# A new order of the calls on four engines in a two-layer sequence kernel, and exponentials that carry their own wait

### What does this kernel compute?

```python
x = x + gated_recurrence(layernorm(x))     # block-diagonal gates, h = a*h + x scan
x = x + lut_ffn(layernorm(x))              # w = lut[idx], 16 entries; silu(gate)*up, 688 wide
x = x + channel_attention(layernorm(x))    # softmax over (q^T k), 256x256 per sequence
x = x + ternary_ffn(layernorm(x))          # weights quantised to scale*{-1,0,1} by groups of 64,
                                           # silu(gate)*up, 1024 wide, then rms_norm, then down
```

### Which lines change?

The calls stay the same in number and in what they compute; their order on GpSimd, ScalarE, VectorE and TensorE is new. One call changes its form: the softmax exponential of ScalarE waits for the bias in the instruction itself, in both halves, where a wait of its own stood ahead of the first half. The diff has some 860 lines; its core:

```diff
             def s_exp(b, e):
-                if e == 0:
-                    act.wait_ge(s_bi, b + 1)
                 s.activation(p_e[b][:, e, :], bank[S_BANK[b]][:, e * D:(e + 1) * D], ACT.Exp, scale=SM_SCALE,
-                             bias=sc_bi[:, b, e:e + 1], accum_out=sc_den[:, b, e:e + 1]).then_inc(s_e, 1)
+                             bias=sc_bi[:, b, e:e + 1], accum_out=sc_den[:, b, e:e + 1])._wait_ge(s_bi, b + 1).then_inc(s_e, 1)
...
 GpSimd, the end
             t_sum_up(6, 0)
-            t_pow(0)
...
             t_sum_up(6, 1)
+            t_pow(0)
             t_pow(1)
...
 TensorE, gates and recurrence among the lookups
+            gate(1, 1)
             lookup(4, 0)
+            turn_back(0)
+            ternary_sum(0, 0)
+            gate(0, 1)
+            ternary_sum(0, 1)
             lookup(4, 1)
-            ternary_sum(0, 0)
-            turn_back(0)
             lookup(4, 2)
-            gate(0, 1)
             lookup(4, 3)
-            gate(1, 1)
...
 TensorE, scores of sequence 0
             qk_product(0)
-            ternary_sum(2, 1)
             qk_product(1)
-            f_up(5, 1)
-            f_down(2, 1)
-            scores(0)
-            f_down(3, 1)
             f_down(4, 1)
             f_down(5, 1)
+            scores(0)
             ternary_sum(3, 0)
             values(0)
+            ternary_sum(3, 1)
             weighted(0)
...
 TensorE, scores of sequence 1
             qk_product(3)
-            ternary_sum(4, 0)
+            ln_turn(4, 0)
+            ternary_sum(4, 1)
+            scores(1)
+            ln_turn(4, 1)
             values(1)
-            scores(1)
-            ln_turn(4, 0)
-            ln_turn(4, 1)
-            ternary_sum(4, 1)
             t_up(0, 0)
+            weighted(1)
             t_up(1, 0)
-            weighted(1)
...
 TensorE, the last stage
             t_up(6, 0)
-            ln_turn(4, 2)
+            t_up(0, 1)
             t_down(2, 0)
-            ln_turn(4, 3)
+            t_up(1, 1)
+            t_up(2, 1)
+            t_up(7, 0)
+            t_up(3, 1)
+            t_up(4, 1)
+            t_down(0, 1)
+            t_down(1, 1)
+            t_up(5, 1)
+            t_down(2, 1)
             t_down(3, 0)
```

More of the change, by code:

```diff
@@ L385, in _ @@
             head_mask()
+            spread_rows()
             gate_blocks()
@@ L406, in _ @@
             load_ternary(5)
+            ln_pow(4, 1)
+            ln_shift(4, 1)
             t_sum_up(1, 0)
             t_sum_up(2, 0)
-            ln_pow(4, 1)
             t_sum_up(3, 0)
-            ln_shift(4, 1)
             t_sum_up(4, 0)
-            t_sum_up(5, 0)
-            t_sum_up(6, 0)
-            t_pow(0)
             t_sum_up(1, 1)
             t_sum_up(2, 1)
+            t_sum_up(5, 0)
             t_sum_up(3, 1)
+            t_sum_up(6, 0)
             t_sum_up(4, 1)
@@ L532, in _ @@
             softplus(2)
+            lookup_high(0)
             ln_norm_odd(1, 0)
-            lookup_high(0)
             ln_copy(1, 0)
             gate_tanh(1, 0, 0)
+            decay_square(0, 0)
+            decay(0, 0)
+            lookup_high(1)
             gate_tanh(0, 0, 0)
-            decay_square(0, 0)
             gate_tanh(1, 1, 0)
-            lookup_high(1)
+            gate_tanh(0, 1, 0)
+            decay(1, 0)
             decay_square(1, 0)
+            lookup_high(2)
             ln_norm_odd(1, 1)
-            gate_tanh(0, 1, 0)
-            decay(0, 0)
             multiplier(0)
-            lookup_high(2)
-            decay(1, 0)
+            ln_copy(1, 1)
             ternary_abs(0)
+            gate_tanh(1, 0, 1)
+            ternary_mean(0, 0)
             lookup_high(3)
-            ln_copy(1, 1)
-            ternary_mean(0, 0)
+            ternary_abs(1)
+            ternary_mean(0, 1)
+            decay_square(0, 1)
+            gate_tanh(1, 1, 1)
+            lookup_high(4)
+            decay_square(1, 1)
+            ternary_mean(1, 0)
+            ln_norm_odd(2, 0)
             gate_tanh(0, 0, 1)
+            decay(0, 1)
+            ln_copy(2, 0)
             gate_tanh(0, 1, 1)
[L554 to L560, removed]
             lookup_high(5)
             decay(1, 1)
-            decay_square(1, 1)
-            ln_copy(2, 0)
-            ternary_mean(0, 1)
+            multiplier(1)
             lookup_high(6)
-            multiplier(1)
             f_silu(0, 0)
             f_silu(1, 0)
-            lookup_high(7)
-            lookup_high(8)
-            ternary_mean(1, 0)
+            f_silu(2, 0)
             f_high(0, 0)
             f_high(1, 0)
-            f_silu(2, 0)
+            lookup_high(7)
+            f_silu(3, 0)
+            ternary_mean(1, 1)
             f_high(2, 0)
-            f_silu(3, 0)
             f_high(3, 0)
+            ln_norm_odd(2, 1)
             f_silu(4, 0)
-            ln_norm_odd(2, 1)
-            f_high(4, 0)
             ln_copy(2, 1)
             f_silu(5, 0)
+            f_high(4, 0)
+            lookup_high(8)
             f_high(5, 0)
-            ternary_out(0)
             f_silu(0, 1)
@@ L588, in _ @@
             f_silu(1, 1)
-            ternary_mean(1, 1)
+            ternary_out(0)
             f_high(1, 1)
             f_silu(2, 1)
+            f_silu(3, 1)
+            f_high(2, 1)
+            f_silu(4, 1)
+            ternary_abs(2)
             ln_norm_odd(3, 0)
[L593 to L596, removed]
+            f_high(3, 1)
+            f_high(4, 1)
+            ternary_mean(2, 0)
             ln_copy(3, 0)
-            f_high(3, 1)
-            ternary_mean(2, 0)
-            f_high(4, 1)
+            f_silu(5, 1)
+            ternary_mean(2, 1)
             ternary_out(1)
+            f_high(5, 1)
             qk_even(0)
-            ternary_mean(2, 1)
-            f_silu(5, 1)
-            f_high(5, 1)
             ternary_abs(3)
@@ L608, in _ @@
             s_exp(0, 1)
-            ternary_out(2)
-            v_copy(0)
             ternary_mean(3, 0)
             ln_norm_odd(3, 1)
+            ternary_mean(3, 1)
+            v_copy(0)
             pb_copy(0)
             ln_copy(3, 1)
-            ternary_mean(3, 1)
+            ternary_out(2)
             ternary_abs(4)
+            ternary_mean(4, 0)
             qk_even(1)
-            ternary_mean(4, 0)
+            ternary_mean(4, 1)
             ln_norm_odd(4, 0)
-            v_copy(1)
             ternary_out(3)
@@ L624, in _ @@
             s_exp(1, 1)
-            ternary_mean(4, 1)
             t_silu(0, 0)
+            v_copy(1)
+            t_high(0, 0)
+            pb_copy(1)
+            ternary_abs(5)
+            t_square(0, 0)
             t_silu(1, 0)
-            ternary_abs(5)
-            pb_copy(1)
-            t_high(0, 0)
+            ternary_out(4)
+            t_silu(2, 0)
             t_high(1, 0)
-            t_silu(2, 0)
-            t_square(0, 0)
+            ternary_mean(5, 0)
+            t_silu(3, 0)
             t_square(1, 0)
-            ternary_mean(5, 0)
-            ternary_out(4)
-            ternary_mean(5, 1)
[L638 to L642, removed]
+            t_high(2, 0)
+            ln_norm_odd(4, 1)
+            t_square(2, 0)
+            t_silu(4, 0)
+            ln_copy(4, 1)
+            t_square(3, 0)
+            t_square(4, 0)
+            ternary_mean(5, 1)
             t_high(3, 0)
             t_high(4, 0)
-            t_square(4, 0)
-            ln_norm_odd(4, 1)
             t_silu(5, 0)
+            t_silu(0, 1)
+            t_square(0, 1)
+            t_silu(1, 1)
+            t_high(0, 1)
+            t_high(5, 0)
+            t_silu(2, 1)
             t_silu(6, 0)
-            ln_copy(4, 1)
             t_square(5, 0)
-            t_high(5, 0)
+            t_high(1, 1)
+            t_high(2, 1)
+            t_square(1, 1)
+            t_silu(3, 1)
+            t_square(2, 1)
+            t_silu(4, 1)
+            t_square(3, 1)
+            t_silu(7, 0)
+            t_high(3, 1)
+            t_square(6, 0)
             t_high(6, 0)
-            t_square(6, 0)
-            t_silu(7, 0)
-            t_silu(0, 1)
+            t_silu(5, 1)
+            t_square(4, 1)
             t_square(7, 0)
@@ L658, in _ @@
             ternary_out(5)
[L659 to L671, removed]
             t_high(4, 1)
-            t_square(4, 1)
+            t_silu(6, 1)
+            t_square(5, 1)
             t_high(5, 1)
-            t_square(5, 1)
-            t_silu(6, 1)
+            t_high(6, 1)
             t_silu(7, 1)
             t_square(6, 1)
-            t_high(6, 1)
             t_square(7, 1)
@@ L899, in _ @@
             clear_blank()
-            entries()
[L901 to L906, removed]
+            table_parts()
+            groups()
+            table_spread(0)
+            gate_bias()
+            softplus(0)
+            table_spread(1)
+            softplus(1)
+            softplus(2)
+            softplus(3)
+            table_spread(2)
+            softplus(4)
+            entries()
```

(287 more changed lines are left out.)

10 lines of the change are left out of this document (4 added, 6 removed).

### What did one profiled run look like?

The page is one execution under the profiler, slowest core; times in us unless marked ns, Lnnn a source line. Parts: engine busy times, 40 slices in busy tenths (PEclk is TensorE's granted clock), DMA queues, the critical chain, the costliest instruction groups (busy, mean ns, idle before and its releaser), DMA issues.

```text
span 126.8 us, 2767 instructions; the slowest of 8 cores (125.7 to 126.8 us)
## 1 busy us (share of the span) xinstructions
PE 117.0 (92%) x1014; PEld 85.8 (68%) x1014; DVE 106.3 (84%) x267; ACT 79.9 (63%) x164; POOL 31.1 (25%) x59
## 2 busy tenths in 40 slices
PE   4999999689899999999999998999699998999990
PEld 1333544145358469998994886747498887899990
DVE  3679999999999999996994997198499999975832
ACT  4100959995979544726588449824898858686720
POOL 6705350000400002201401005006101394244620
PEclk9999999999999999999999999999999999999999
DMA  2898899935000000004102206100600000000022
GB/s 29 177 311 280 278 260 171 275 147 165 5 3 0 5 0 0 0 5 61 25 0 41 47 0 68 15 0 0 84 2 0 5 0 0 0 3 5 0 83 83
DMA packets 5293, 8.34 MB, mean 66 GB/s; under 512 B 544, under 2 KB 3616, under 8 KB 5280
## 3 DMA queue, kind: packets, MB, share of 16 engines
q1 hardware_dynamic: 3648, 6.59, 17.4%
q0 software_dynamic: 1632, 1.57, 9.4%
HBM read 9.21 MB, written 0.52 MB: 77 GB/s over the span
## 4 chain that ended last, share of the span: by engine, by line
PE 73%; DVE 15%; ACT 5%; issue 3%; POOL 2%; DVEq 0%; POOLq 0%; ACTq 0%
PE bank L1156 45%; PE bank L1193 16%; PE bank L1182 6%; PE bank L1173 3%; DVE th_lo L887 2%; DVE f_sh L884 2%; PE bank L1315 1%; DVE mask L792 1%; DVE q_a L860 1%; PE bank L1246 1%; DVE q_a L852 1%; POOL ln_rs L368 1%; DVE q_a L856 1%; ACT p_e L506 1%; DVE p_n L880 1%
## 5 line engine op out<-in xcount | busy, mean ns | idle before, releaser
L1193 PE MATMUL bank<-mask,table 128*32 128x512 bf16 (+1 forms) x432 | 25.1, 369 | 1.5 <-DVE fw_lo L799 1.0
L792 DVE TENSOR_SCALAR mask<-idx,entry 128x2048 bf16<-128x2048 int16 (+1 forms) x36 | 24.4, 713 | 0.8 <-DMA idx<-gu_idx 0.8
L368 POOL TENSOR_TENSOR ln_rs<-ln_ve,minus_half 128x2 f32<-128x2 f32 x8 | 8.8, 1103 | 47.3 <-DVE ln_ve L772 47.3
L1193 PEld LDWEIGHTS bank<-mask,table 128*32 128x32 bf16 x432 | 9.9, 96 | 14.4 <-DVE mask L792 4.7
L1156 PE MATMUL bank<-n_hi,tw 128*128 128x256 f32 x64 | 16.6, 296 | 1.9 <-DVE n_lo L782 1.5
L1156 PE MATMUL bank<-n_lo,tw 128*128 128x256 f32 x64 | 15.7, 283 | 0.0
L1156 PEld LDWEIGHTS bank<-n_hi,tw 128*128 128x128 f32 x64 | 12.2, 191 | 2.9 <-DVE n_lo L782 2.1
L1156 PE MATMUL bank<-n_hi,fw_hi 128*128 128x256 f32 x44 | 13.3, 303 | 0.0
L377 POOL TENSOR_TENSOR t_acc<-t_acc,t_sq 128x256 f32<-128x256 f32 x12 | 9.2, 764 | 15.9 <-ACT t_sq L528 15.4
L1156 PE MATMUL bank<-n_lo,fw_hi 128*128 128x256 f32 x44 | 12.5, 283 | 0.0
L1156 PE MATMUL bank<-n_hi,fw_lo 128*128 128x256 f32 x44 | 12.4, 283 | 0.0
(11 more groups left out here) (134 smaller groups left out, 290.4 us busy)
## 6 DMA issues: line engine op xcount, KB each, us to landing
idx<-gu_idx SPq DMA_DIRECT2D x4, 512.0 KB, 8.7
idx<-dn_idx SPq DMA_DIRECT2D x3, 512.0 KB, 4.2
q_b<-w_gu POOLq DMA_DIRECT2D x4, 256.0 KB, 6.1
idx<-gr_idx SPq DMA_DIRECT2D x2, 384.0 KB, 6.7
xr<-L_attn_x SPq DMA_DIRECT2D x2, 256.0 KB, 8.1
q_b<-w_pr POOLq DMA_DIRECT2D x2, 256.0 KB, 4.1
out<-xr SPq DMA_DIRECT2D x4, 128.0 KB, 1.7
qkw<-L_attn_Wq SPq DMA_DIRECT2D x1, 256.0 KB, 4.7
```

The costliest lines, as they stand in the source:

```text
L368: g.tensor_tensor(rs[k][:, tiles(b)], ve[k][:, tiles(b)], minus_half[:], ALU.pow)._wait_ge(ln_ve[k], b + 1).then_inc(ln_rs[k], 1)
L792: ins = v.tensor_scalar(mask[n % MR][:, :, 0:w], idx[l % IR][:, 0:4 * w].rearrange("p (j w) -> p j w", w=w), entry[:, e:e + 1], None, ALU. ...
L1193: last = mm(lookup_bank(l)[j * QUAD:(j + 1) * QUAD, :], table[:, e, k, :], mask[n % MR][:, j, 0:w], start=(e, k) == (0, 0), stop=(e, k) == ...
```

### How fast was the old version?

| what | value |
|---|---|
| time, median of 3 runs | 128.4 us (128.38 to 139.12) |
| profiled execution, its own time | 128.43 us |
| span of its slowest core | 126.8 us |
| TensorE matmul busy | 117.0 us (92%) |
| VectorE busy | 106.3 us (84%) |
| ScalarE busy | 79.9 us (63%) |
| GpSimd busy | 31.1 us (25%) |
| granted TensorE clock, by core | 0.997 to 1.0 |

### Did it help?

The edit saved 0.57% of the run time.

The changed kernel takes 127.97 us, the kernel before 128.75 us, medians of 20 runs each. The ratio of the undisturbed runs is 0.9943, interval 0.9928 to 0.9959, so about 0.7 us, where 1.9 us were forecast.

The account below looks back on a forecast made before the run. The prediction took TensorE to bound the kernel through most of the span, so a new order could win only its idle time. It summed 128.4 - 1.2 - 0.6 - 0.6 + 0.5 = 126.5 us, range 123.8 to 129.0.

Parts of the forecast that it names:

- The gates and the recurrence, ordered earlier among the lookups, give 0.6 us: From 22.8 to 35 us: ordering them earlier wins 0.6 us of TensorE's 1.92 us idle time.
- The late scores of sequence 0 and the table load ahead of time cancel: Sequence 0's softmax: cover lost by late scores is paid for by the 1.28 us table load running early; counted as zero.
- Scores ahead of values gives back 1.2 us: Second sequence's chain: the copy and subtraction for t_up(0,0) run under the scores(1) and values(1) products, saving 1.2 us.
- The waits that the forecast listed for this chain: Second sequence's chain: TensorE waited 1.5 us for the normalised input's low part and 0.5 us for the softmax weights.
- The alternating sequences give 0.6 us in the last stage: From 92 us on: both sequences' calls alternate, giving TensorE work while VectorE multiplies; a gain of 0.6 us.
- New waits cost 0.5 us: No place given: since VectorE's total work is unchanged, new waits add 0.5 us.
- The slower outcome that was named: Load still after the bias, late scores(0) leaving TensorE waiting 1.28 us more, late t_pow(0) holding back results: 129.8 us.

Follow-up runs that it names:

- the four kernels with the new last stage: Changed kernel, 127.97 us; it with weight transfers far ahead, 126.87 us; it with the exponential's wait apart, 129.66 us; old order to about 74 us, new behind, 128.31 us.

### Why the prediction failed in size, and what the runs showed

The direction was right and the forecast of 126.5 us was 1.5 us too low, inside its range; the gain was 0.7 us where 1.9 us were summed. **The main cause:** the new order makes TensorE wait, between the two qk products of sequence 1, for a ternary sum whose weights arrive by a transfer that lands at another time on each core (3.9 to 5.1 us after its issue). With the four later weight transfers issued far ahead, in tiles of their own, and nothing else altered, the changed kernel took 126.87 us in place of 127.97 us, ratio 0.9850 to the kernel before in place of 0.9943, so 1.2 us less; the same edit to the kernel before did nothing (1.0009). That the change is a gain at all hangs on one edit: with the exponential's wait put apart again the kernel took 129.66 us, ratio 1.0065.

- **"The gates and the recurrence, ordered earlier among the lookups, give 0.6 us."** Too small. TensorE had been idle 1.92 us from 22.8 to 35 us and was idle 0.03 us after. By 74 us, at a point where both orders have done the same calls, the slowest core was 1.6 us ahead and the middle one 1.4 us. Up to the end of lookup(3, 3), at 24.4 us before and 24.7 us after, nothing was gained. What went is what TensorE waited for in the next ten microseconds of the kernel before: 1.0 us for VectorE to clear the lookup's bank (lookup_low(2) at 24.59 us, after at 21.58 us), 0.35 us for a mask and 0.46 us for the normalised input. So the largest part came from VectorE's order and not from the gates. The bank's wait, core 4 before:

```profile
PE bank L1193 <- DVE fw_lo L799: 1.0, 1, 1.0
```

- **"The late scores of sequence 0 and the table load ahead of time cancel."** Half right. The own wait lets the load run ahead of the bias: it began at 73.92 us, right behind ScalarE's work ahead of it, and the exponential right behind it; with the wait apart it began at 75.15 us. Without the own wait the way from ternary_sum(3,0), the first sum of the fourth ternary round, to the attended product of sequence 0 took 7.1 us or more on seven of eight cores. With it, that way still takes 5.75 us for 5.26: TensorE waits 0.8 us for a mean that ScalarE takes only behind both exponentials, as the sum ternary_sum(3,1) had moved ahead of the weighted product; before, it waited 0.46 us for the weights. The term counted as zero was a loss of 0.5 us. The Trainium skill, page "ScalarE: Activation LUTs", section "What ACT_TABLE_LOAD costs", has about 1283 ns for the load; the traces agree with 1.28 us.
- **"Scores ahead of values gives back 1.2 us."** Right where no transfer interferes: the way from the attended product of sequence 0 to the first t_up took 10.95 us before and 10.06 us with the loads ahead, 0.9 us less. In the changed kernel as it is, cores 1, 3 and 5 have that too, but core 7 needs 11.19 us, 0.25 us more than before. The forecast never asked what this stretch waits for besides TensorE's neighbours: a ternary sum had moved ahead of a qk product, and its transfer is now issued at 78.3 us in place of 76.1 us, as ternary_add(2), which frees the tile, had moved behind VectorE's work for the softmax (77.02 us for 74.81 us). The waits that the forecast listed for this chain lie in three places: 1.2 us ahead of t_up(0,0), 0.3 us ahead of t_up(0,1) in the last stage, and the 0.5 us for the softmax weights ahead of the weighted product of sequence 0, not in the second sequence's chain. Core 4 before:

```profile
78.16 1.99 PE L1156 MATMUL bank<-vow,p_n 128*128 128x256 f32 x8 [0.46 <-DVE p_n L880]
...
91.78 0.39 PE L1156 MATMUL bank<-n_hi,tw 128*128 128x256 f32 x1 [1.20 <-DVE n_lo L782]
```

- **"The alternating sequences give 0.6 us in the last stage."** Partly: from t_up(0,0) to TensorE's end 31.9 us became 31.5 us on some cores and 32.1 us on others, the slowest among them. The two lengths go with two VectorE calls of the last ternary round, a multiply (ternary_hat(5)) and a subtraction (ternary_sub(5)). In the profiles of the four kernels with the new last stage they took 1.24 to 1.27 us on all 14 cores where this way took 32.1 or 32.2 us, and TensorE then waited 1.1 us for the low half (th_lo); on the other 18 cores they took 0.68 to 0.69 us and the wait was 0.5 us or less.
- **"New waits cost 0.5 us."** This is the step that failed: the term was too small. The 0.5 us at the softmax filled it alone, and the wait for the transfer added 1.1 us (the second qk product followed the first by 3.07 us on core 7 and by 1.94 us on core 1).
- **The slower outcome that was named**, 129.8 us, needed the load to stay behind the bias. The run with the wait apart took 129.66 us, but the nearness is in part luck. The three cores that set its time (127.6 to 127.9 us) had lost 1.3 us more to a granted clock of 0.50, which the forecast did not have; the other five ended at 125.5 to 127.1 us, at most 0.3 us behind the slowest core of the kernel before. The late t_pow(0) cost nothing: from TensorE's end to the core's end it was 3.1 us before and after.

Without the transfer the sum would nearly have held: 1.5% of 128.91 us is 1.9 us of gain. That is luck of two errors that cancel. On core 2 with the loads ahead, one of the three slowest there, the opening gave 1.5 us where 0.6 us were summed, and the last stage lost 0.2 us where 0.6 us were to be gained; the softmax cost 0.5 us, and the way to the first t_up gave 0.9 us.

### What carries over to other kernels?

When an order is changed, list for each moved call what it waits for, through every engine down to the transfer, and ask when that transfer is now issued: the tile that must come free first may be freed by a call that moved too. On eight cores a landing that varies by 1.2 us (3.9 to 5.1 us for the transfer issued near 78 us) is paid at its longest, so transfers on the path belong far ahead or behind work that covers their worst case. A wait written into the instruction lets the activation table load run under it. It was worth 1.3 us around the softmax here (7.08 us became 5.75 us), where the path ran through the exponential, and nothing in the old order, where VectorE's list came between.

### What the chip showed that was not expected

- A 256 KB transfer of weights issued by GpSimd, one at a time behind 58 us, landed on the cores of the changed kernel after 3.3 to 5.1 us; core 1 had a median of 3.8 us and core 7 of 4.8 us in the same execution. The Trainium skill, page "DMA: Bandwidth & Descriptors", section "Anatomy of one DMA — SWDGE (gpsimd) path", fits 2.0 us plus the bytes over 436 GB/s, an estimate of 2.6 us here. The measured times are longer, and they decide.
- With the exponential's wait apart, TensorE waited 2.0 us for the mean inside a busy stretch on cores 1 to 4 and 7. Behind it the granted clock was 0.50 (the 1.2 GHz level) for some 3 us on cores 1, 2 and 6, which cost 1.3 us each (10.17 us from ternary_sum(3,0) to the third qk product, 8.91 us on core 0). Cores 3, 4 and 7, with the same wait, and core 0 stayed at 1.00. The Trainium skill, page "TensorE: Matmul & The Clock Gate", section "Part 1: The HAM clock gate", describes a gate that halves the clock after idle time, and this trace agrees with its two levels. In the changed kernel itself no core had it from 2 to 121 us.
- The multiply and the subtraction of VectorE in the last stage took 1.24 to 1.27 us each on 14 cores and 0.68 to 0.69 us on 18, beside sums of GpSimd both times. The multiply began 0.04 to 0.06 us behind GpSimd's sum where it was long and 0.02 to 0.04 us behind it where it was short, so the two cases, with 0.6 us between them by TensorE's end, start almost alike; what decides is not shown. The changed kernel, core 7 and core 1:

```profile
108.99 3.72 POOL L377 TENSOR_TENSOR t_acc<-t_acc,t_sq 128x256 f32<-128x256 f32 x4 [4.61 <-ACT t_sq L526]
109.05 1.24 DVE L854 TENSOR_TENSOR q_a<-q_a,q_c 128x1024 bf16<-128x1024 bf16 x1
```

```profile
107.56 5.20 POOL L377 TENSOR_TENSOR t_acc<-t_acc,t_sq 128x256 f32<-128x256 f32 x5 [4.62 <-ACT t_sq L526]
107.59 0.68 DVE L854 TENSOR_TENSOR q_a<-q_a,q_c 128x1024 bf16<-128x1024 bf16 x1
```

The Trainium skill, page "SBUF — State Buffer", section "SBUF: two separate sides", says that VectorE instructions with two SBUF inputs and GpSimd instructions that read SBUF take turns at a shared port pair, one blocking the other for a whole instruction. The long times fit that; that the short ones overlap a GpSimd sum as well is not explained, and no run isolated it.
